# A graph network's two sweeps over the adjacency: a third accumulator set, byte tallies, and weights in fewer transfers

### What is the reference?

```python
deg = jnp.maximum((adj != 0).astype(jnp.float32).sum(-1), 1.0) ** (-0.5)
h = jnp.maximum(_layernorm(x), 0.0)
for k in range(2):
    agg = adj @ h
    h = jnp.tanh(jnp.concatenate([agg, h], axis=1) @ W0[k])
x = x + h
h = jnp.maximum(_layernorm(x), 0.0)
x = x + relu((h - deg[:, None] * (adj @ h)) @ W + b)
```

### Which lines change?

- `row_blocks` replaces `sweep_columns`: rows 1 to 3 of sweep 0 also take double blocks of later rows (`EARLY`), interleaved with their own singles, and rows 2 to 5 no longer have those. So three rows are open at once, and `side`, used by the later column sweeps, is the third pair of banks.
- The tallies are bytes, one for each row, and last through both sweeps. Each row is cast once to bf16 by ScalarE (`cast_tally`) and summed once by TensorE: 8 passes of `counts` instead of 15, all in sweep 1.
- The weights come in 9 transfers instead of 11, with one semaphore for each weight; the first products wait for the two of `w0` alone. One group is prepared before the first block, and the second and the next two within the first two blocks.

```diff
+EARLY = {1: [(2, 0), (3, 0)], 2: [(3, 1), (4, 0), (4, 1)], 3: [(4, 2), (5, 0), (5, 1), (5, 2)]}
+def row_blocks(row, nb):
     if row == 0:
+        return [(0, col) for col in range(1, nb)] + [(0, 0)]
+    before = {block for r in range(1, row) for block in EARLY.get(r, [])}
+    single = [(row, col) for col in range(row + 1, nb)]
+    double = [(row, col) for col in range(row) if (row, col) not in before] + EARLY.get(row, [])
+    double.sort(key=lambda block: block[1])
+    blocks = []
+    if row > 1 and (row, 0) not in before:
+        blocks, double = double[:1], double[1:]
+    while single or double:
+        blocks += single[:1] + double[:1]
+        single, double = single[1:], double[1:]
+    return blocks + [(row, row)]
...
-        tally = [sb(f"tally{n}", [P, 2 * BLK], BF16) for n in range(2)]
+        tally = sb("tally", [P, NB, 2 * BLK], U8)
+        tally_bf = sb("tally_bf", [P, 2 * BLK], BF16)
...
+        banks = [acc[0], acc[1], side]
...
-            def counts(n, key):
-                pe.wait_ge(counted, PAIRS * TALLY[key] + PAIRS)
+            def counts(r):
+                pe.wait_ge(tally_cast, NB - r)
...
             prepare_turn(0)
-            pe.wait_ge(weights_in, 11 * 16)
+            pe.wait_ge(w0_in, 2 * 16)
             prepare_products(0)
-            prepare_turn(1)
-            prepare_products(1)
             for i, col in enumerate(FIRST):
                 ahead = {}
-                if i + 2 < NB:
+                if i == 0:
+                    ahead = {1: lambda: prepare_turn(1), 3: lambda: prepare_products(1)}
+                elif i == 1:
+                    ahead = {0: lambda: prepare_turn(2), 1: lambda: prepare_products(2),
+                             2: lambda: prepare_turn(3), 3: lambda: prepare_products(3)}
+                elif i + 2 < NB:
                     ahead = {1: lambda: prepare_turn(i + 2), 3: lambda: prepare_products(i + 2)}
-                pe.wait_ge(cat_kept, 2 * (i + 1))
+                pe.wait_ge(cat_kept, 2 * i + 1 if i < 2 else 2 * (i + 1))
...
+                    if fresh and r > 2:
+                        pe.wait_ge(agg2_kept, 2 * (r - 2))
...
             stream((1, LAST - 2, LAST), second(two, True), {2: lambda: h2_turn(LAST)})
+            counts(LAST)
             g2_product(LAST)
...
-                        between = {1: lambda: step_counts(row), 3: lambda: x2_turn(row)}
+                        between = {1: lambda: counts(row), 3: lambda: x2_turn(row)}
...
+            def cast_tally(r):
+                act.wait_ge(counted, PAIRS * TALLY[CLOSES[r]] + PAIRS)
+                if r < LAST:
+                    act.wait_ge(counts_done, LAST - r)
+                nc.scalar.copy(tally_bf[:, :], tally[:, r]).then_inc(tally_cast, 1)
...
                         nc.scalar.copy(partial[lo:hi, r, :], acc[r % 2][half][lo:hi, :]).then_inc(agg3_kept, 1)
+                cast_tally(r)
                 keep_feats(NB + q)
```

More of the change, by code:

```diff
@@ L6 @@
 BF16 = mybir.dt.bfloat16
+U8 = mybir.dt.uint8
 ALU = mybir.AluOpType
@@ L20 @@
 W3 = 3 * F
-def sweep_columns(row, nb):
-    upper = list(range(row + 1, nb))
+EARLY = {1: [(2, 0), (3, 0)], 2: [(3, 1), (4, 0), (4, 1)], 3: [(4, 2), (5, 0), (5, 1), (5, 2)]}
+def row_blocks(row, nb):
     if row == 0:
[L27 to L35, removed]
+        return [(0, col) for col in range(1, nb)] + [(0, 0)]
[10 more added lines that the diff above has]
+    return blocks + [(row, row)]
 def load_order(nb):
     last = nb - 1
-    blocks = [(0, row, col) for row in range(nb) for col in sweep_columns(row, nb)]
+    blocks = [(0, *block) for row in range(nb) for block in row_blocks(row, nb)]
     blocks += [(1, last - 1, last), (1, last - 2, last), (1, last, last), (1, last - 3, last), (1, last - 2, last - 1)]
@@ L60, in is_counted @@
         return col <= row if sweep == 0 else col > row
-    TALLY = {key: n for n, key in enumerate(key for key in ORDER if is_counted(key))}
+    COUNTED = [key for key in ORDER if is_counted(key)]
+    TALLY = {key: n for n, key in enumerate(COUNTED)}
+    OPENS = {row: next(key for key in COUNTED if key[1] == row) for row in range(NB)}
+    CLOSES = {row: next(key for key in reversed(COUNTED) if key[1] == row) for row in range(NB)}
     COLUMN = {key: n for n, key in enumerate(key for key in ORDER if key[0] == 1 and key[2] <= key[1])}
@@ L98, in gnn_program @@
         rstd = sb("rstd", [P, KT])
-        tally = [sb(f"tally{n}", [P, 2 * BLK], BF16) for n in range(2)]
+        tally = sb("tally", [P, NB, 2 * BLK], U8)
+        tally_bf = sb("tally_bf", [P, 2 * BLK], BF16)
         degree = sb("degree", [P, NB * KT])
         minus_half = sb("minus_half", [P, NB * KT])
[L102 to L105, removed]
+        w0 = sb("w0", [P, 2, P])
+        w1 = sb("w1", [P, P + F])
         w3 = sb("w3", [P, P])
+        w0a, w0x, w1a, w1x = w0[:, 0], w0[:, 1], w1[:, 0:P], w1[:, P:P + F]
         bias = sb("bias", [P, F])
@@ L114, in gnn_program @@
         side = [pb(f"side{n}", [P, HALF]) for n in range(2)]
+        banks = [acc[0], acc[1], side]
         ring_full = [sem(f"ring_full{s}") for s in range(RING)]
         x_in = [sem(f"x_in{g}") for g in range(NB)]
-        weights_in = sem("weights_in")
+        w0_in = sem("w0_in")
+        w1_in = sem("w1_in")
+        w3_in = sem("w3_in")
+        bias_in = sem("bias_in")
         out_stored = sem("out_stored")
@@ L143, in gnn_program @@
         counted = sem("counted")
+        tally_cast = sem("tally_cast")
         count_read = sem("count_read")
@@ L204, in second, with apart @@
                 return emit
-            def apart(pair):
-                one, two = first(pair), second(pair, True)
+            def apart(pair, fresh):
+                one, two = first(pair), second(pair, fresh)
                 def emit(col, n, s, k):
@@ L234, in to_nodes @@
                 for m in range(QT):
-                    mm = nc.tensor.matmul(prod[:, m * P:(m + 1) * P], src[:, m * P:(m + 1) * P], weights[:, :],
+                    mm = nc.tensor.matmul(prod[:, m * P:(m + 1) * P], src[:, m * P:(m + 1) * P], weights,
                                           start=True, stop=True, skip_group_check=True)
                 mm.then_inc(prod_done, 1)
-            def counts(n, key):
-                pe.wait_ge(counted, PAIRS * TALLY[key] + PAIRS)
+            def counts(r):
+                pe.wait_ge(tally_cast, NB - r)
                 for k in range(KT):
@@ L243, in counts @@
                         lo = s * BLK + k * P
-                        mm = nc.tensor.matmul(prod[:, place(k):place(k) + 1], tally[n % 2][:, lo:lo + P], ones[:, :],
+                        mm = nc.tensor.matmul(prod[:, place(k):place(k) + 1], tally_bf[:, lo:lo + P], ones[:, :],
                                               start=(s == 0), stop=(s == 1), skip_group_check=True)
@@ L258, in prepare_products @@
                     pe.wait_ge(cat_kept, 2 * i)
-                nc.tensor.matmul(side[0][:, :], w0x[:, :], feat_t[:, :], start=True, stop=True, skip_group_check=True)
+                nc.tensor.matmul(side[0][:, :], w0x, feat_t[:, :], start=True, stop=True, skip_group_check=True)
                 to_nodes(feat_t, w0a)
             def x1_products(row):
-                pair = acc[row % 2]
+                if row == 0:
+                    pe.wait_ge(w1_in, 4 * 16)
+                pair = banks[row % 3]
                 pe.wait_ge(act_ready, row + 1)
                 pe.wait_ge(cat_kept, 2 * NB + row)
-                if row > 0:
-                    pe.wait_ge(count_read, row)
-                nc.tensor.matmul(pair[1][0:F, :], w1x[F:P, :], act_t[F:P, :], start=(row == 0), stop=False,
+                nc.tensor.matmul(pair[1][0:F, :], w1x[F:P], act_t[F:P, :], start=(row == 0), stop=False,
                                  skip_group_check=True)
-                nc.tensor.matmul(pair[0][F:P, :], w1x[0:F, :], act_t[0:F, :], start=(row == 0), stop=False,
+                nc.tensor.matmul(pair[0][F:P, :], w1x[0:F], act_t[0:F, :], start=(row == 0), stop=False,
                                  skip_group_check=True)
@@ L275, in own_part @@
                 pe.wait_ge(cat_kept, 2 * NB + row + 1)
-                stream((0, row, row), second(acc[row % 2]))
+                stream((0, row, row), second(banks[row % 3]))
                 owned[row] = pairs[0]
-                counts(row, (0, row, row))
             def x2_turn(r):
@@ L290, in g2_product @@
             def g2_product(r):
+                if r == LAST:
+                    pe.wait_ge(w3_in, 2 * 16)
                 pe.wait_ge(feat_kept, 2 * NB - r)
-                pe.wait_ge(count_read, 2 * NB - 1 - r)
+                pe.wait_ge(count_read, NB - r)
                 pe.wait_ge(cat_kept, 3 * NB + 2 * (LAST - r))
-                to_nodes(feat_t, w3)
+                to_nodes(feat_t, w3[:, :])
             def g2_kept(r):
                 pe.wait_ge(cat_kept, 3 * NB + 2 * (NB - r))
-            def step_counts(r):
```

(98 more changed lines are left out.)

### What does the profiler show before the change?

One profiled execution on the slowest core, in us unless ns is written; L12 is line 12 of the kernel. 1 busy time (PEld: TensorE's weight loads), 2 busy tenths in 40 slices (PEclk: granted clock), 3 DMA queues, 4 the chain that ended last, 5 costly groups with the idle time before them and its releaser, 6 DMA issues.

```text
span 1460.2 us, 12040 instructions
## 1 busy us (share of the span) xinstructions
PE 1411.3 (97%) x5056; PEld 558.8 (38%) x5056; DVE 705.2 (48%) x503; ACT 62.4 (4%) x110; POOL 37.6 (3%) x25
## 2 busy tenths in 40 slices
PE   4999999999999999999999999999999999999986
PEld 2433233333333444444433443434434433443321
DVE  4322341625455746928814572817527713942033
ACT  1210000000000000000001000000000000000000
POOL 2100000000000000000000000000000000000200
PEclk9999999999999999999999999999999999999999
DMA  9999999998996977957965999999999999999998
GB/s 370 420 422 376 421 388 422 397 423 365 401 421 265 422 332 284 422 215 313 380 227 230 409 397 381 371 358 422 340 396 422 360 350 422 420 340 373 421 421 331
DMA packets 77030, 542.07 MB, mean 371 GB/s; under 512 B 9392, under 2 KB 9392, under 8 KB 11440
## 3 DMA queue, kind: packets, MB, share of 16 engines
q1 hardware_dynamic: 76032, 541.10, 91.6%
q10 hardware_dynamic: 944, 0.20, 0.1%
HBM read 539.16 MB, written 2.10 MB: 371 GB/s over the span
## 4 chain that ended last, share of the span: by engine, by line
PE 89%; DMA 9%; ACTq 1%; DVE 0%; issue 0%; ACT 0%; SPq 0%; DVEq 0%
PE acc L177 71%; PE side L177 13%; DMA ring<-in_adj 8%; PE prod L235 2%; PE turned L229 1%; DMA bias<-in_b 1%; PE side L259 1%; PE acc L268 1%; PE prod L244 0%; ACTq L566 0%; ACT cat L560 0%; DVE square L490 0%; DVE centred L487 0%; DVE square L484 0%; DVE xres L493 0%
## 5 line engine op out<-in xcount | busy, mean ns | idle before, releaser
L177 PE MATMUL acc<-ring,cat 128*128 128x512 f32 (+1 forms) x3296 | 1087.1, 594 | 7.2 <-DMA ring<-in_adj 5.4
L177 PEld LDWEIGHTS acc<-ring,cat 128*128 128x128 f32 (+1 forms) x3296 | 430.2, 164 | 636.1 <-issue 620.4
L430 DVE SCALAR_TENSOR_TENSOR tally<-ring,tally 128x2048 bf16<-128x2048 f32 x241 | 552.4, 2292 | 238.4 <-DMA ring<-in_adj 222.8
L177 PE MATMUL side<-ring,cat 128*64 128x512 f32 x1152 | 259.4, 597 | 9.8 <-DMA ring<-in_adj 9.8
L177 PEld LDWEIGHTS side<-ring,cat 128*64 128x64 f32 x1152 | 78.3, 137 | 167.5 <-issue 147.9
L478 DVE TENSOR_TENSOR partial<-partial,side 128x512 f32<-128x512 f32 x35 | 24.0, 687 | 163.5 <-PE side L177 163.5
L456 DVE TENSOR_TENSOR pre<-acc,partial 64x512 f32<-64x512 f32 x14 | 9.6, 689 | 120.9 <-PE acc L177 120.7
L618 POOL TENSOR_TENSOR rstd<-var,minus_half 128x8 f32<-128x8 f32 x16 | 26.2, 1638 | 1310.1 <-DVE var L409 1310.1
L448 DVE TENSOR_TENSOR pre<-acc,partial 64x512 f32<-64x512 f32 x16 | 11.0, 688 | 98.9 <-PE acc L177 98.6
L415 DVE SCALAR_TENSOR_TENSOR node<-centred,rstd 128x512 f32<-128x512 f32 x16 | 11.1, 692 | 47.8 <-PE turned L229 33.9
L427 DVE TENSOR_SCALAR tally<-ring 128x2048 bf16<-128x2048 f32 x15 | 18.4, 1224 | 24.6 <-DMA ring<-in_adj 24.4
(11 more groups left out here) (48 smaller groups left out, 190.9 us busy)
## 6 DMA issues: line engine op xcount, KB each, us to landing
ring<-in_adj SPq DMA_DIRECT2D x512, 1024.0 KB, 13.4
xres<-in_x SPq DMA_DIRECT2D x8, 256.0 KB, 16.0
out<-xres SPq DMA_DIRECT2D x8, 256.0 KB, 17.2
w0a<-in_w ACTq DMA_DIRECT2D x2, 16.0 KB, 6.1
w0x<-in_w ACTq DMA_DIRECT2D x2, 16.0 KB, 7.5
w1a<-in_w ACTq DMA_DIRECT2D x2, 16.0 KB, 8.0
w<-in_w ACTq DMA_DIRECT2D x2, 16.0 KB, 8.9
w1x<-in_w ACTq DMA_DIRECT2D x2, 16.0 KB, 9.6
```

The lines of the kernel that those rows point to most:

```text
L177: return nc.tensor.matmul(out, weights, ring[:, n % RING, s, half * HALF:(half + 1) * HALF], start=start, stop=False, skip_group_check=True)
L430: nc.vector.scalar_tensor_tensor(out=dst[:, :], in0=tiles, scalar=0.0, in1=dst[:, :], op0=ALU.not_equal, op1=ALU.add).then_inc(counted, 1)
```

### How long did it take before?

| | us |
|---|---|
| time, median of 3 (lowest to highest) | 1460.74 (1459.68 to 1461.95) |
| the profiled execution: its time, its span | 1462.05, 1460.2 |
| TensorE matmuls, busy | 1411.3 (97%) |
| VectorE busy | 705.2 (48%) |
| ScalarE busy | 62.4 (4%) |
| load queue of adj and x, packet time | 91.6% of 16 engines' span |

### Did it help?

The kernel now needs 1.4% more time.

The changed kernel takes 1481.62 us (median of 6, 1479.98 to 1485.92), the kernel before 1461.56 us (median of 6, three of them the runs of the table above): a ratio of 1.0143, 95% interval 1.0131 to 1.0155. It is 20 us slower. The profiled executions have spans of 1460.2 and 1478.2 us, 18.0 us apart.

The account below looks back on a forecast made before the run. TensorE was taken to set the pace (1,411 of 1,460 us busy), with loads of adj where blocks carry one product. Likely gains of 18 us against about 20 us lost summed to about +1 us: 1461.5 us, range 1453 to 1469.

Parts of the forecast that it names:

- gains of 18 us: Earlier first products, fewer load stalls in rows 0 to 3 and seven dropped count passes: at most 22, likely 18 us.
- losses of 20 us: Sweep with rows 5 to 0: TensorE's counts wait for ScalarE's queued cast, about 20 us, less 1 in the last row.
- 2.4 had been forecast: Last row: the 3.4 us wait per row for the cast, less 1 because loads bound the tail.
- 3.4 us per row ... about 20 us are lost: Rows 5 to 0: counts reached at 1327.34 us wait for saves and a 2 us cast until about 1330.8 us.
- the waits for loads that the mixed order removes in rows 0 to 3: Stalls of 7 us in rows 1 and 2, about 10 with rows 0 and 3; mixing doubles should return most.
- 3.5 us for the count passes: Seven of fifteen count passes go, at 0.48 to 0.55 us each: 3.5 us gained.
- some 9 us, less a little because row 0 then runs close to the loads: Kernel start: awaiting two transfers instead of eleven, first self products start near 12 to 13 us, not 21.26 us.
- the 0.5 us forecast: The first count_read wait adds 0.5 us to the losses.
- The way to a slower time that the prediction named: Early start comes to nothing against the loads, only 12 us gained, 1468 us; chance of slower 0.33.
- the forecast sum (+1 us): Whole kernel: gains and losses together about +1 us, called no change; chance of the same 0.36.

### Why was the prediction wrong?

The prediction was 1461.5 us, no change, from gains of 18 us and losses of 20 us that nearly cancel. The kernel takes 1481.62 us, 1.43% more than before (1.31 to 1.55%). Both sums were off, and to the same side.

**The main cause.** In each of the rows 5 to 0 of sweep 1 TensorE waits 3.3 us for ScalarE's cast of the tally, and after five of these six waits it works at half clock for a while. With the count pass moved one column block later, and nothing else, the changed kernel takes 1448.54 us instead of 1481.62: the whole loss is there, 33 us, and without it the rest of the change makes the kernel 12.7 us faster than the one before (1461.28 us in the same measurement). With TensorE merely kept busy during the wait, by matmuls that nobody reads, it takes 1467.97 us, so of the 33 us about 14 are the clock and 19 the wait. By the traces, row by row, 11 us are the clock and 20 the wait.

**The losses: the wait was right, the clock was missing.** The cast is queued on ScalarE behind the two saves of the row. The prediction read from the kernel before that these saves end 1.4 us after TensorE reaches the count pass, added 2 us for the cast, and got 3.4 us a row, some 20 us in six rows. Measured are 3.29 us, with a cast of 1.90 us, and the last row lost 3.0 us, where 2.4 had been forecast because loads bound the tail. The Trainium skill, ScalarE: Activation LUTs, section "What ACT_TABLE_LOAD costs", states for an activation with immediate scale and bias 186 ns and 0.833 ns an element; an estimate from that for 2,048 elements is 1.89 us. The trace agrees, though it lists the instruction as a cast (1.90 us). The step that failed is "3.4 us per row ... about 20 us are lost": it priced an idle TensorE by the idle time alone. In five of the six rows the granted clock fell from 1.00 to 0.50 around the end of the wait (in three before it, in two up to 1.1 us behind it), sixteen matmuls that take 3.65 us took 5.2 to 6.5, and the five rows from 5 to 1 lost 4.9 to 6.3 us each. The Trainium skill, TensorE: Matmul & The Clock Gate, section "HAM oscillation — how this bites in real kernels", describes such a fall of a kernel whose matmuls wait for transfers between bursts, each burst starting at the slow clock; the trace agrees for a wait on another engine, in five of six cases. All six rows together lost 31 us where 19 had been forecast.

**The gains: the earlier start was mis-sized.** The prediction put the earlier start at some 9 us and the waits for loads that the mixed order removes in rows 0 to 3 at about 10, took off a little, added 3.5 us for the count passes and called 18 us likely. The start did come 9.45 us earlier (11.81 instead of 21.26 us), but by the end of sweep 0 all gains together were 13.5 us, 3.4 of them the seven count passes of 0.48 us that are no longer there. The other 10.1 us are mostly the mixed order. With the early double blocks taken out beside the new start, sweep 0 ends 8.8 us later (last sum at 754.89 instead of 746.13 us). With 7.6 us of the old start put back beside the mixed order, it ends 2.5 us later. Without the mixing the new start keeps only 1.2 us of its 9.45 (759.50 less 754.89, less 3.4 for the count passes). So the second step that failed is "some 9 us, less a little because row 0 then runs close to the loads": it measured 1.2 to 2.5 us, and no less beside the mixed order than without it.

What takes from the start is the loads. They moved 421 GB/s from 40 to 300 us in the changed kernel and 407 in the kernel before, and with the new start alone TensorE's waits for them in the first 320 us rise from 5.4 to 11.7 us. How far a single trace can be trusted here is seen from three kernels with the same sweep 0, whose last sums start within 1.1 us (745.07 to 746.13 us). The third accumulator set brought two new waits of 1.3 us each, for the save that frees a set.

**What held.** The mixing is worth 8.8 us where about 10 had been put down, the byte tally costs VectorE the same 2.29 us a load, the first wait for the counts of row 7 is the 0.5 us forecast, and TensorE bounds sweep 1: every us of the wait came out at the end, but for a little in the last row. The way to a slower time that the prediction named, an early start that comes to nothing and 1468 us, did happen and is the smaller part: of the some 17 us between the forecast sum (+1 us) and the two spans (+18 us), about 5 are gains that did not come and about 11 the clock, which was not named.

### What carries over to other kernels?

A short step on a nearly idle engine (here 1.9 us on a ScalarE that is 5% busy) cost its full length here, and more, because the next instruction of the engine that sets the pace waited for it; put that instruction where its input is long done, which here was one block further on and worth 33 us. When TensorE has to wait, count the slow matmuls behind the wait as well, and read the granted clock in windows of a few us, since over the whole span it was still 0.989. An earlier start counted here only as far as the loads were ahead of it: look at the load rate over the stretch that follows before putting down the full gain.

### What did the runs show of the hardware?

- The clock fell after idle times of 3.3 us, and not every time: after the sixth wait, in row 0 of sweep 1, also 3.29 us long, the granted clock stayed at 1.00 and sixteen matmuls took 3.65 us. After the other five they took 5.2 to 6.5 us. What made the sixth differ is not shown.
- With eleven matmuls of the identity by itself, 2.72 us of work in a wait of about 3.4, the clock stayed at 1.00 in all six rows of the profiled run (mean granted clock 0.999).
- In the passage between the sweeps, from the last sum of sweep 0 to that of row 6 in sweep 1, the clock fell after waits as short as 2.2 and 1.2 us, in some executions only: the same instructions took 37.6 us in the profiled runs of three of the kernels and 42.2 in those of two others, by the clock alone. That is a quarter of the 18 us that this change was to gain, so two kernels are better compared by their traces, stretch by stretch, than by one time each.
